# Counting TensorE's work by drains instead of by its products, in a four-stage graph network

### What does this kernel compute?

```python
def _conv(x, src, dst, Wq, bq, Wk, bk, Wv, bv, Ws, bs):
    n = x.shape[0]
    q = (x @ Wq + bq).reshape(n, H, HD)
    k = (x @ Wk + bk).reshape(n, H, HD)
    v = (x @ Wv + bv).reshape(n, H, HD)
    alpha = jnp.sum(q[dst] * k[src], axis=-1) / jnp.sqrt(jnp.float32(HD))
    amax = jax.ops.segment_max(alpha, dst, num_segments=n)
    ex = jnp.exp(alpha - amax[dst])
    denom = jax.ops.segment_sum(ex, dst, num_segments=n)
    attn = ex / (denom[dst] + 1e-16)
    msg = v[src] * attn[:, :, None]
    out = jax.ops.segment_sum(msg, dst, num_segments=n).reshape(n, H * HD)
    return out + x @ Ws + bs
...
x = _layernorm(x + _L0_gnn_ref(...))   # 5 convolutions, the first 4 with layernorm, gelu and a residual
x = _layernorm(x + _L1_gnn_ref(...))   # relational attention, 4 edge types
x = _layernorm(x + _L2_gnn_ref(...))   # two layers normalised by degree: segment_sum(h[src] * norm)
x = _layernorm(x + _L3_gnn_ref(...))   # weighted sum of h[src], a leaky relu
```

### What does the change do?

A new function issues a drain on TensorE and lets the drain raise the semaphore. It is used for the softmax turns where C is 1 (all five convolutions), for the quads of the first four convolutions, and for the quads of the degree layers. The same exchange as in `turn_alpha` is made in `tails_to_rows`, `turn_carries` and `turn_weights`. Everywhere else the last product raises the semaphore as before; nothing else is changed.

```diff
+    def done_by(pe, name):
+
+        nc.tensor.drain().then_inc(sem(name), 1)
...
+        def step_done(pe, b, tag, name, last):
+
+            if b["C"] == 1:
+                done_by(pe, tag + name)
+            else:
+                last.then_inc(sem(tag + name), 1)
+
         def turn_alpha(pe, b, tag, par, G, pM):
 
             pe.wait_ge(sem(tag + "alpha"), (G + 1) * QG)
-            nc.tensor.transpose(pM[:, 0:128], b["alpha"][:, par, :, :].rearrange("p h t -> p (h t)"),
-                                ident[:, :]).then_inc(sem(tag + "lt"), 1)
+            last = nc.tensor.transpose(pM[:, 0:128], b["alpha"][:, par, :, :].rearrange("p h t -> p (h t)"), ident[:, :])
+            step_done(pe, b, tag, "lt", last)
...
@@ conv_edges, scores
-                        last.then_inc(sem(tag + "qx"), 1)
+                        if deg is None:
+                            done_by(pe, tag + "qx")
+                        else:
+                            last.then_inc(sem(tag + "qx"), 1)
@@ conv_edges, sums
-                        last.then_inc(sem(tag + "agg"), 1)
+                        if deg is None:
+                            done_by(pe, tag + "agg")
+                        else:
+                            last.then_inc(sem(tag + "agg"), 1)
```

More of the change, by code:

```diff
@@ L460, in softmax_weights, with tails_to_rows @@
             link.done()
+        def step_done(pe, b, tag, name, last):
[3 more added lines that the diff above has]
+                last.then_inc(sem(tag + name), 1)
         def turn_alpha(pe, b, tag, par, G, pM):
             pe.wait_ge(sem(tag + "alpha"), (G + 1) * QG)
-            nc.tensor.transpose(pM[:, 0:128], b["alpha"][:, par, :, :].rearrange("p h t -> p (h t)"),
-                                ident[:, :]).then_inc(sem(tag + "lt"), 1)
-        def tails_to_rows(b, tag, pM):
+            last = nc.tensor.transpose(pM[:, 0:128], b["alpha"][:, par, :, :].rearrange("p h t -> p (h t)"), ident[:, :])
+            step_done(pe, b, tag, "lt", last)
+        def tails_to_rows(pe, b, tag, pM):
             C = b["C"]
             nc.tensor.matmul(pM[0:C, 128:256], b["F"][:, :, P - 1], ident[:, :], start=True, stop=True)
-            nc.tensor.matmul(pM[0:C, 256:384], b["B"][:, :, 0], ident[:, :], start=True,
-                             stop=True).then_inc(sem(tag + "rows_ready"), 1)
+            last = nc.tensor.matmul(pM[0:C, 256:384], b["B"][:, :, 0], ident[:, :], start=True, stop=True)
+            step_done(pe, b, tag, "rows_ready", last)
         def turn_tails(pe, b, tag, G, pM):
             pe.wait_ge(sem(tag + "tails_ready"), G + 1)
-            tails_to_rows(b, tag, pM)
+            tails_to_rows(pe, b, tag, pM)
         def turn_sum_tails(pe, b, tag, G, pM):
@@ L489, in turn_carries @@
             nc.tensor.matmul(pM[:, 384:384 + C], b["ini_row"][:, 0, :], ident[0:C, 0:C], start=True, stop=True)
-            nc.tensor.matmul(pM[:, 384 + C:384 + 2 * C], b["ini_row"][:, 1, :], ident[0:C, 0:C], start=True,
-                             stop=True).then_inc(sem(tag + "ini_ready"), 1)
+            last = nc.tensor.matmul(pM[:, 384 + C:384 + 2 * C], b["ini_row"][:, 1, :], ident[0:C, 0:C], start=True,
+                                    stop=True)
+            step_done(pe, b, tag, "ini_ready", last)
         def copy_alpha(act, b, tag, G, pM):
@@ L508, in turn_weights @@
             nc.tensor.matmul(pX[:, 128:128 + C], head_sel[:, :], b["factor"][:, :], start=True, stop=True)
-            nc.tensor.transpose(pX[:, 0:128], b["ex"][:, :], ident[:, :]).then_inc(sem(tag + "att_turned"), 1)
+            last = nc.tensor.transpose(pX[:, 0:128], b["ex"][:, :], ident[:, :])
+            step_done(pe, b, tag, "att_turned", last)
         def copy_weights(act, b, tag, par, G, pX):
```

### What does the profiler show before the change?

The page is one execution under the profiler, slowest core; times in us unless marked ns, Lnnn a source line. Parts: engine busy times, 40 slices in busy tenths (PEclk is TensorE's granted clock), DMA queues, the critical chain, the costliest instruction groups (busy, mean ns, idle before and its releaser), DMA issues. The chain is left out here.

```text
span 6202.5 us, 88389 instructions
## 1 busy us (share of the span) xinstructions
PE 3735.7 (60%) x18519; PEld 3055.9 (49%) x18737; DVE 3399.1 (55%) x9520; ACT 1625.2 (26%) x3735; POOL 3905.1 (63%) x3751
## 2 busy tenths in 40 slices
PE   5666666666666666668874666664443444555553
PEld 3556456645564555455643666643333333444442
DVE  7666566655665566656655666643334334544441
ACT  4333333333433333334542222210000000211110
POOL 4577377727772777377724666427774776488883
PEclk6887767776777777778986555555555555755556
DMA  7656466636663666365525332221111111566663
GB/s 230 178 174 178 122 179 177 177 110 181 183 176 100 191 180 175 96 196 175 172 68 127 71 69 68 45 77 52 52 52 46 52 52 43 112 105 105 105 100 74
DMA packets 765268, 748.35 MB, mean 121 GB/s; under 512 B 173841, under 2 KB 640802, under 8 KB 764578
## 3 DMA queue, kind: packets, MB, share of 16 engines
q0 software_dynamic: 199680, 383.63, 25.4%
q1 hardware_dynamic: 542530, 350.18, 19.5%
q10 hardware_dynamic: 22752, 11.28, 0.6%
HBM read 653.35 MB, written 91.27 MB: 120 GB/s over the span
## 5 line engine op out<-in xcount | busy, mean ns | idle before, releaser
L605 POOL DMA_INDIRECT kvconv<-kv_tab,src_all x1664 | 1631.1, 980 | 896.9 <-issue 671.1
L605 POOL DMA_INDIRECT rowsg_<-h_tab,src_all x832 | 794.1, 954 | 458.4 <-issue 252.9
L2007 POOL DMA_INDIRECT sum_tab<-ysw_,idxw_ x416 | 649.7, 1562 | 140.0 <-issue 105.8
L605 POOL DMA_INDIRECT rows_r<-rel_tab,idx_r x416 | 418.9, 1007 | 414.6 <-POOLq L1301 163.1
L605 POOL DMA_INDIRECT kvlast<-kv_tab,src_all x416 | 410.6, 987 | 218.2 <-issue 121.3
L989 ACT ACTIVATE Sconv<-s8conv 128x512 f32<-128x512 fp8e4 x384 | 240.7, 627 | 367.4 <-PE pA1conv L949 260.7
L1051 DVE TENSOR_TENSOR msgconv<-kvconv,sm_attEconv 128x512 f32<-128x512 f32 x416 | 285.3, 686 | 82.4 <-PE pA0conv L949 37.7
L949 PEld LDWEIGHTS pA0conv<-Sconv,msgconv 128*128 128x128 f32 x1664 | 305.7, 258 | 13.8
L949 PE MATMUL pA0conv<-Sconv,msgconv 128*128 128x128 f32 x1664 | 304.3, 344 | 12.8 <-issue 7.1
L949 PEld LDWEIGHTS pA1conv<-Sconv,msgconv 128*128 128x128 f32 x1664 | 287.1, 243 | 16.3
L949 PE MATMUL pA1conv<-Sconv,msgconv 128*128 128x128 f32 x1664 | 278.8, 324 | 10.6 <-issue 8.7
(11 more groups left out here) (680 smaller groups left out, 9382.0 us busy)
## 6 DMA issues: line engine op xcount, KB each, us to landing
qwinconv<-q_tab SPq DMA_DIRECT2D x1664, 64.0 KB
kvconv<-kv_tab,src_all POOLq DMA_INDIRECT x1664
st8conv<-st_tab SPq DMA_DIRECT2D x52, 512.0 KB
s8conv<-s_tab SPq DMA_DIRECT2D x52, 512.0 KB
qwinlast<-q_tab SPq DMA_DIRECT2D x416, 64.0 KB
hwinw_<-h_tab SPq DMA_DIRECT2D x416, 64.0 KB
srcbw_<-in_src_row SPq DMA_DIRECT2D x104, 256.0 KB
kv_tab<-stageconv_n SPq DMA_DIRECT2D x28, 512.0 KB, 3.0
```

The lines of the kernel that those rows point to most:

```text
L605: nc.gpsimd.indirect_dma_start(rows[:, par * TG + t, :], None, tab, bass.IndirectOffsetOnAxis(ap=idx[:, g * TG + t:g * TG + t + 1], axis=0 ...
L2007: nc.gpsimd.indirect_dma_start(sum_tab[k], bass.IndirectOffsetOnAxis(ap=idx[:, t:t + 1], axis=0), ys[:, t, :], None, compute_op=ALU.add).t ...
```

### What were the times without the change?

| | before |
|---|---|
| median of 3 runs | 6213.77 us |
| profiled execution | 6204.26 us, span 6202.5 us |
| TensorE, matmul | 3735.7 us busy (60%) |
| VectorE | 3399.1 us (55%) |
| ScalarE | 1625.2 us (26%) |
| GpSimd | 3905.1 us (63%) |
| mean granted TensorE clock | 0.66 |

### What did the forecast say?

It took GpSimd's gathers to bound most of the kernel (2130 us in four convolutions, 1040 us in two degree layers). Nothing for the steady state and 2 us for the convolutions' ends gave 6216 us, range 6200 to 6236, so no change.

### What happened to the run time?

Slower: a run takes 1.1% more time than it did.

The kernel with drains takes 6280.31 us (median of 6 runs, 6269.68 to 6288.74) against 6213.19 us before (6 runs, 6205.04 to 6219.3): 1.0107 times as long, 95% interval 1.0094 to 1.012. It is slower by 67 us.

The account below looks back on a forecast made before the run.

Parts of the forecast that it names:

- A drain costs TensorE no more than the emptying of its pipeline, 0.23 us: On TensorE, behind a product: a drain can cost the time its pipeline empties, bounded by 0.23 us.
- The gathers bound the steady state and TensorE has room, so nothing is lost there: Steady state: at most 5 us for 22 drains in a group's some 41 us of gathers; TensorE has room, nothing counted.
- At the end of a layer about 12 sums pass through a drain, 0 to 2.8 us a layer: Each convolution's end: about 12 chain links at 0 to 0.23 us each, 0 to 11 us in four layers; 2 us taken.
- Slower because the granted clock falls: Layer ends and node stage: drain gaps lower the clock, 10 us more per boundary, about 6255 us; slower by over 0.2%: 0.25.
- The degree layers pay nothing: Two degree layers, bound by 1040 us of gathers: drains cost only at their last quad; no separate size given.

### Why was the prediction wrong?

The main cause: a drain shuts TensorE's whole queue, so that the register load at the head of each convolution sum, which used to run beside the products ahead of it, is paid in the open. The load takes 0.33 us; at the end of a layer the gap ahead of the next sum became 0.62 us, and with the load moved in front of the drain it is 0.23 us at most sums and 0.38 us at the others. With that move alone, and every drain in place, the kernel took 6215.59 us beside 6207.27 us for the kernel before, where the change takes 6280.31 us beside 6213.19: 8 us are left of 67.

- *A drain costs TensorE no more than the emptying of its pipeline, 0.23 us.* This is the step that failed. The figure for the emptying itself comes out, mostly: a gap of 0.23 us is what a drain leaves when the next sum's load no longer stands behind it (0.38 us at about one sum in eight). That is in part luck, as 0.23 us was read from ScalarE's start behind a product, and not from TensorE's own queue. But 0.62 us was paid, since the load that stands behind the drain came on top. The prediction looked at how long a reader waits for a product, and not at what the same queue does between two products. The Trainium skill, "TensorE: Matmul & The Clock Gate", section "Step-by-step: what each phase is for", says that the sequencer takes up the next instruction without waiting for a product to leave the array. The trace of before agrees: the load ran at 1302.3 us while the products went on to 1303.18.

- *The gathers bound the steady state and TensorE has room, so nothing is lost there.* Half right: the gathers do bound it, but the loss there is not nothing. With drains at the sums alone, or everywhere but at the sums, no gather came late. With both, messages fell behind and GpSimd waited up to 3.7 us for a buffer. The gap ahead of the sums is not enough to explain it, as it is 42 to 43 us in a stretch of 400 us with all drains and with drains everywhere but at the sums. What TensorE had to spare is its wait ahead of the softmax products: 108 us in that stretch before, 103 and 69 us with the two parts alone, and 40 us with both, where gathers came late. With the load ahead only at the layers' ends it is 35 us, 12 gathers came late and 55 us were lost; with the load ahead everywhere it is 72 us, none came late, and 8 us were lost. So the steady state costs some 46 us by the medians of these two runs, and 37 us by the stretches of gathers in their traces; in the profiled execution of the change these stretches grew by 20 us. The prediction set 5 us a group, 22 drains without the 8 open loads, against the mean room of a group. The room was not used up on average; that single turns ran out of it fits the waits, but was not traced turn by turn.

- *At the end of a layer about 12 sums pass through a drain, 0 to 2.8 us a layer.* The place was right, the size and the reason were not: the term was priced at up to 0.23 us for each sum, and the period of the last sums went from 1.27 to 1.88 us, 0.61 us more. The prediction had every sum wait for the cast and the weighing behind the sum before. In the kernel before, only every second one waits, 0.17 us for the weighing, and the others start 0.05 us behind the product ahead (1303.23 against 1303.18); with the drains TensorE's own queue sets the period. The time from the last gather to the last sum rose from some 37 to some 46 us, the pauses between the layers by 29.5 us in four. With the load ahead everywhere but there the kernel lost 36 us, against 8 us: 28 us for the four ends.

- *Slower because the granted clock falls.* The time did end on the slower side, but not in this way. From the last gather to the last sum the granted clock was 0.64 to 0.72 in the four layers before and 0.71 to 0.85 after; it fell only in the first layer, by 0.01, and in the second it rose from 0.69 to 0.77. From the last sum to the next layer's first gather, where the node stage runs, it was 0.85 to 0.90 before and 0.88 to 0.92 after, and these four stretches were shorter by 5 us in all (219.8 and 214.8 us).

- *The degree layers pay nothing.* Right: from their first to their last gather it takes 1101.5 us before and 1102.5 us after. TensorE waits there for gathered rows: from 4200 to 5240 us, ahead of the products into one of its eight accumulators, 75.8 us before and 84.1 us after.

- Another reading, that readers hear of a product later when a drain tells them, is ruled out: with the product raising the semaphore and a drain that raises nothing behind it, the kernel took 6282.5 us, beside 6280.31 us for the change. The cast behind a sum starts 0.17 us after the product with the drain's signal and 0.15 us with the product's.

What stays open: the parts don't add up exactly. 46 us for the steady state, 28 for the ends and 8 for the drains themselves make 82 us, where the change loses 67 and the kernel with drains that raise nothing 75. The kernels in which gathers come late scatter by 19 to 25 us from run to run, the others by 5 to 15 us, and the sizes of the two losses can't be told more closely than that. The last 8 us were not separated by a run; in the trace of the kernel with the load ahead everywhere the four pauses are 8 us longer than before (380.7 for 372.5 us), while the last convolution's gathers take as long as before (536.5 for 536.1 us), which points to the 0.23 us gaps at the layers' ends.

### What carries over to other kernels?

In this kernel a drain was not a slower way to signal: it stopped what TensorE's queue would have done ahead, so price it by what stands behind it in that queue (register loads, address arithmetic, waits) and not by the pipeline alone. If a drain is needed, put loads that the next step wants in front of it. And mean idle time of an engine off the bottleneck is no room as such: part of it may be gaps that the change itself opened. Look at the waits that can still shrink and at how far the engine's results are ahead of the buffer that the bottleneck waits for; here two additions that fit alone did not fit together.

### What did the runs show of the hardware?

A load of four offsets into TensorE's registers took 327 to 352 ns before and 327 to 350 ns after (median 332 in both), from 300 to 2500 us. The Trainium skill, "DMA: Bandwidth & Descriptors", section "Latency and other measured facts", gives about 600 ns as the floor of a `tensor_load`; the loads of this kernel are shorter, and the measurement decides. Behind products of 1.05 us a drain left a gap of 0.23 us on TensorE at most sums when the next load stood in front of it, and 0.62 us when the load stood behind it. The reader of its signal started 0.02 us later than with the product's own signal, in the pair of sums compared.
